# Four VectorE operations moved from ahead of the state update to behind it

### Which function is being tuned?

```python
def step(S, inp):                       # 128 chunks, one after another
    qi, ki, vi, ei = inp
    kh = jnp.einsum('bchd,bhde->bche', ki, S)
    target = vi - ki
    mu = jnp.mean(kh, -1, keepdims=True)
    rstd = jax.lax.rsqrt(jnp.var(kh, -1, keepdims=True) + EPS)
    kh_hat = (kh - mu) * rstd
    g = w * kh_hat + b - target
    gw = g * w
    v_new = (gw - jnp.mean(gw, -1, keepdims=True) - kh_hat * jnp.mean(gw * kh_hat, -1, keepdims=True)) * rstd
    A = jnp.where(tri, jnp.einsum('bchd,bshd->bhcs', qi, ki), 0.0) * jnp.transpose(ei, (0, 2, 1))[:, :, None, :]
    qh = jnp.einsum('bchd,bhde->bche', qi, S) - jnp.einsum('bhcs,bshe->bche', A, v_new)
    o = qi + _ln(qh, w, b)
    S = S - jnp.einsum('bchd,bche->bhde', ki * ei[..., None], v_new)
    return (S, o)
...
og = o * jax.nn.sigmoid(gate.reshape(B, T, H, Dh))
og = og * jax.lax.rsqrt(jnp.mean(og * og, -1, keepdims=True) + EPS)
o = og.reshape(B, T, D) * norm_w
return o @ Wo
...
# feed-forward, weights rounded to float8
gate = jax.nn.silu(_quantized_matmul(x, gate_w, gate_scale))
up = _quantized_matmul(x, up_w, up_scale)
return _quantized_matmul(gate * up, down_w, down_scale)
```

### What does the change do?

In VectorE's program alone, the two f products of the first feed-forward round of a step (ffn_f, chunk 1) and its low part (ffn_fl, chunk 2) go from ahead of scan_state to behind it, and so does the transpose to ogT (post_ogT, chunk 6). In chunk 1 f now follows tail_x1 (even steps) and precedes x_stats (odd steps); in chunk 2 fl follows pair_xl (odd steps) and prep_kss; in chunk 6 the transpose is the first operation behind scan_state.

```diff
                     if j == 1 and scan and t > 0:
                         prep_thR(t, s)
-                    if j == 1 and 0 in ffn:
-                        ffn_f(*ffn[0])
                     if j == 2 and post:
                         post_n(t - 1, o)
-                    if j == 2 and 0 in ffn:
-                        ffn_fl(*ffn[0])
...
                     if j == 6 and post:
                         post_on(t - 1)
-                        post_ogT(t - 1)
                     if j == 7 and prep:
                         prep_rR(t + 1, o)
                     if scan:
...
                     if j == 1:
                         if tail and not s:
                             tail_x1(t - 2)
+                        if 0 in ffn:
+                            ffn_f(*ffn[0])
                         if norm and s:
                             x_stats(t + 2)
...
                         if prep:
                             prep_kss(t + 1)
+                        if 0 in ffn:
+                            ffn_fl(*ffn[0])
...
                     if j == 6:
+                        if post:
+                            post_ogT(t - 1)
                         if prep:
                             prep_bx(t + 1)
                         if fin:
```

### Where does the old version spend its time?

One profiled execution on the slowest core, in us unless ns is written; L12 is line 12 of the kernel. 1 busy time (PEld: TensorE's weight loads), 2 busy tenths in 40 slices (PEclk: granted clock), 3 DMA queues, 4 the chain that ended last, 5 costly groups with the idle time before them and its releaser, 6 DMA issues.

```text
span 911.0 us, 22854 instructions
## 1 busy us (share of the span) xinstructions
PE 796.7 (87%) x8260; PEld 562.6 (62%) x8260; DVE 673.5 (74%) x2695; ACT 500.8 (55%) x1330; POOL 486.5 (53%) x858
## 2 busy tenths in 40 slices
PE   5767666777988999999999999999999999889795
PEld 2444343535756676767667676766666757677594
DVE  2587887878777787878887888778777877766332
ACT  1657575665765556564647465656465555523231
POOL 4355546546465464656465656565655556536222
PEclk9776878779889999999999999999999999989898
DMA  8011121121110001000100010000100010001000
GB/s 265 13 47 59 36 66 40 44 63 36 59 36 1 26 2 47 2 25 2 48 2 25 1 32 18 25 2 2 47 3 24 3 47 2 2 1 47 1 24 23
DMA packets 16720, 28.47 MB, mean 31 GB/s; under 512 B 3520, under 2 KB 3520, under 8 KB 16608
## 3 DMA queue, kind: packets, MB, share of 16 engines
q1 hardware_dynamic: 16608, 27.02, 9.5%
HBM read 22.82 MB, written 4.19 MB: 30 GB/s over the span
## 4 chain that ended last, share of the span: by engine, by line
PE 60%; DVE 15%; POOL 9%; ACT 8%; issue 6%; DMA 1%; SPq 0%; POOLq 0%; DVEq 0%; ACTq 0%
PE bank L556 17%; PE bank L398 16%; PE bank L589 8%; PE bank L539 4%; PE bank L516 4%; POOL rho L1003 3%; PE bank L405 3%; PE bank L493 3%; ACT BDk L758 2%; PE bank L502 2%; PE bank L524 2%; DVE work L1284 1%; PE bank L419 1%; PE bank L425 1%; DVE f L1361 1%
## 5 line engine op out<-in xcount | busy, mean ns | idle before, releaser
L1003 POOL TENSOR_TENSOR rho<-sy,cst 128x2 f32<-128x2 f32 x128 | 89.6, 700 | 248.9 <-DVE sy L1257 248.9
L516 PEld LDWEIGHTS bank<-VX,BDkR 128*64 128x64 f32 x1024 | 46.9, 144 | 96.6 <-issue 55.0
L516 PE MATMUL bank<-VX,BDkR 128*64 128x64 f32 x1024 | 58.4, 237 | 51.5 <-DVE VX L1293 49.8
L1300 DVE TENSOR_TENSOR SQ<-SQ,bank 128x128 f32<-128x128 f32 x128 | 36.7, 286 | 85.2 <-PE bank L516 84.3
L589 PE MATMUL bank<-DW,fh 128*128 128x512 f32 x192 | 82.1, 428 | 1.5 <-DVE fl L1367 1.5
L772 ACT ACTIVATE BDkR<-kR,cst 128x128 f32<-128x128 f32 x256 | 81.5, 399 | 0.0
L758 ACT ACTIVATE BDk<-bank 32x256 f32<-32x256 f32 x124 | 46.6, 376 | 62.0 <-DVE kR L1202 54.3
L813 ACT ACTIVATE qhR<-bank 128x64 f32<-128x64 f32 x128 | 28.3, 221 | 94.3 <-PE bank L524 93.7
L589 PE MATMUL bank<-DW,fl 128*128 128x512 f32 x192 | 76.7, 400 | 0.0
L1084 POOL TENSOR_TENSOR fl<-f,fh 128x512 fp32r<-128x512 f32 x32 | 45.7, 1427 | 52.2 <-ACT fh L705 31.5
L1279 DVE SCALAR_TENSOR_TENSOR work<-work,rho,rR 128x32 f32<-128x32 f32 x256 | 53.1, 249 | 25.7 <-POOL rho L1003 25.2
(11 more groups left out here) (154 smaller groups left out, 2149.7 us busy)
## 6 DMA issues: line engine op xcount, KB each, us to landing
xt<-in_x SPq DMA_DIRECT2D x16, 256.0 KB, 2.8
x<-in_x SPq DMA_DIRECT2D x16, 256.0 KB, 2.9
out<-x SPq DMA_DIRECT2D x16, 256.0 KB, 2.0
yb<-in_gate_w SPq DMA_DIRECT2D x12, 256.0 KB, 2.7
yb<-in_up_w SPq DMA_DIRECT2D x12, 256.0 KB, 2.7
yb<-in_down_w SPq DMA_DIRECT2D x12, 256.0 KB, 2.7
Wk<-in_wk SPq DMA_DIRECT2D x1, 1024.0 KB, 8.3
Wv<-in_wv SPq DMA_DIRECT2D x1, 1024.0 KB, 9.9
```

The lines of the kernel that those rows point to most:

```text
L516: ins = mm(dS[p, e], bdkr[:, gh, j % 4, p], VX[:, e], start=True, stop=True, skip_group_check=True)
L1003: tt(dst, src, cst[:, C_NH:C_NH + n], ALU.pow).then_inc(*one)
```

### What were the times without the change?

| | |
|---|---|
| median of 3 runs | 910.83 us (908.21 to 913.09) |
| the profiled execution | 913.09 us, span 911.0 us |
| PE busy | 796.7 us (87%) |
| DVE busy | 673.5 us (74%) |
| ACT busy | 500.8 us (55%) |
| POOL busy | 486.5 us (53%) |
| DVE idle ahead of the addition to S (L1300), for PE | 84.3 us, 85 of 128 times |
| PE idle ahead of L516, for VX | 85.1 us (weight loads and matmuls), 45 times |
| PE idle ahead of L493, for S | 4.5 us, 10 times |

### Faster or slower?

The edit cost 1.1% of the run time.

The kernel with the change takes 920.03 us (median of 4 runs, 917.28 to 921.45) against 910.41 us for the kernel before (4 runs, 908.21 to 913.09): a ratio of 1.0107, 95% interval 1.0076 to 1.0138. It is slower by 9.6 us.

What follows compares the result with a forecast made beforehand. The prediction took the mid-kernel to be bound by a ring through TensorE, VectorE and GpSimd, where only delays to VX or S count. Terms of 3.4, 3.6 and 0.5 us made 7.5, less about 1: 917.3 us, range 911.5 to 922.0.

Steps and rivals of the forecast that it cites:

- f and fl in even steps: Chunks 1 to 3 of even steps: f and fl moved behind S mostly fit into idle time, costing perhaps 0.5 us in all.
- a deduction: Whole kernel: about 1 us taken off the 7.5 us sum of losses, for waits that overlap.
- Nothing is gained ahead of S: Chunks 2 and 6: VectorE already idled 1.30 and 0.91 us for TensorE's update, so freed time brings S no earlier.
- fl costs its whole length in five odd steps: Chunk 3 statistics, odd steps 5 to 13: no idle time ahead, so fl's 0.68 us falls wholly on VX, 3.4 us.
- The transpose costs about 3.6 us over six odd steps: Chunk 7, odd steps: the 0.71 us transpose delays VX, y normalization and qh's release, about 3.6 us after some slack.
- the whole ring: Each mid-kernel chunk: TensorE reads state, VectorE and GpSimd build VX, TensorE makes the update, VectorE adds it to S.
- The other side: First third: if S bounds it, earlier S(6) and S(1) repay odd-step losses, staying at 911 us; within 0.5% had chance 0.29.

### Why was the prediction right, and which term was mis-sized?

The kernel got slower, 910.4 to 920.0 us, and the forecast was 917.3 us with a range of 911.5 to 922.0 us. The direction, the mechanism and the places of the odd steps were right. One term, f and fl in even steps, came out six times as large as said, a deduction should not have been made, and a gain in step 4 was not foreseen.

**The cause.** VectorE works through its instructions in order. Ahead of the addition to S it waits for TensorE's update anyway, so what stood there was free; behind S it has to get to the next chunk's statistics, from which VX and TensorE's next update hang. The four moved operations went from places that were free in nearly every step to places that lie in the chain wherever the next statistics, or the S after them, have no idle time ahead of them. For the transpose this is shown by exchange: with the transpose alone moved the kernel took 914.4 us against 911.2 us, and with the transpose moved just as late but one statistic of similar length taken out from behind S, it took 909.6 us. For f and fl it rests on where the time is lost, and on TensorE not waiting for f or fl before the last chunk is done.

**Nothing is gained ahead of S: right from step 5 to step 14, wrong in step 4.** The wait of VectorE for TensorE's update grew from 84.3 to 100.9 us, as the time freed there was only waited. In step 9, 1.30 us of idle time ahead of S became 1.83 us in chunk 2, and 0.91 us became 1.67 us in chunk 6. In chunk 2 of step 4, fl took 1.75 us with no idle time between it and S; with fl alone moved S came 1.56 us sooner there, and with everything moved 0.77 us sooner. In step 15, too, S had no idle time ahead of it in chunks 1 and 6: it came 0.74 and 0.64 us sooner there, of which the next chunks lost 0.50 and 0.64 us again.

**fl costs its whole length in five odd steps, 3.4 us: right.** With fl alone moved, chunk 3 of steps 5, 7, 9, 11 and 13 took 0.60 or 0.61 us longer each, 3.0 us together. It is 0.08 us less per step than the 0.68 us that fl takes: operations that follow each other on VectorE overlap by about that much in the trace (fl starts at 516.86 us, the next one at 517.46 us).

**The transpose costs about 3.6 us over six odd steps: right in place, a little high.** With the transpose alone moved it was 0.53 or 0.54 us in chunk 7 in five steps with some 0.05 us behind them, about 3 us, and next to nothing in the sixth (step 15, where chunk 6 won what chunk 7 lost). In even steps the idle time of 0.75 us ahead of the statistics of chunk 7 took it in, as said.

**f and fl in even steps cost 0.5 us in all: the step that failed.** With all moved it is 0.5 us or more in each even step: 0.50, 0.52, 0.85, 0.50 and 0.60 us in steps 6 to 14, which make 3.0 us. The forecast said that both operations mostly fit into slack there. That holds for fl by itself (0.00 us in four of five even steps), but not for f, and not for both. With f alone moved an even step lost 0.40 us, because fl, which stayed ahead of S of chunk 2, left no idle time there. With both moved fl is out of that way, but f's delay meets it in the next chunk. The kernel after in step 8:

```profile
462.65 0.85 DVE L1361 SCALAR_TENSOR_TENSOR f<-bank,us,f 128x256 f32<-128x256 f32 x2
463.42 0.23 DVE L1257 BATCH_NORM_STATS2 sy<-bank 128x6 f32<-128x68 f32 x1
...
465.84 0.19 POOL L1012 TENSOR_TENSOR nb_f<-nm_f,rs_f 128x1 f32<-128x1 f32 x1
...
466.06 0.81 ACT L835 ACTIVATE xn<-x,nb_f,rs_f 128x512 f32<-128x512 f32 x1 [1.89 <-POOL nb_f L1012]
...
466.59 0.29 DVE L1300 TENSOR_TENSOR SQ<-SQ,bank 128x128 f32<-128x128 f32 x1
...
466.78 0.58 ACT L736 ACTIVATE xn_dv_rT<-bank 128x512 f32<-128x512 f32 x1
...
467.39 0.69 DVE L1186 TENSOR_REDUCE kss<-xn_dv_rT 128x16 f32<-128x512 f32 x1 [0.52 <-ACT xn_dv_rT L736]
...
471.22 0.31 PEld L516 LDWEIGHTS bank<-VX,BDkR 128*64 128x64 f32 x8 [0.48 <-DVE VX L1293]
```

f delays the statistics of chunk 2 (L1257). GpSimd takes the power of those statistics first and does the tail's norm behind it, so nb_f comes later; ScalarE waits for nb_f and gets to the square of k (L736) later; kss, a sum of that square (L1186), which started 0.40 us behind S of chunk 2 in the kernel before, starts 0.80 us behind it, and fl stands behind kss. The delay went around through three engines' queues and met fl again in chunk 3, where VX had only 0.51 us of slack. Of the loss, 0.15 us comes ahead of that, in chunk 2: the late VX with the next operation behind it, which ends just ahead of S. That the detour makes the 0.35 us of chunk 3 is read from the trace; no kernel was run that breaks it alone. Timed, f alone cost 4.0 us, of which its places in the trace show 2.3 us; where the rest comes from stays open.

**About 1 us was taken off for waits that overlap: wrong.** The losses do not overlap; each shifts the whole ring. From the end of step 4 to the end of step 15 the additions to S fell 8.8 us behind, about 3 us each for fl in odd steps, the transpose, and f and fl in even steps. Timed apart, f, fl and the transpose cost 4.0, 1.6 and 3.2 us, 8.7 us together before rounding; all at once they cost 9.6 us. That 8.8 and 9.6 us are so near is in part luck: S was 1.55 us behind at the end of step 2 and 0.16 us ahead at the end of step 4, and the work behind the last chunk took 2 us less after the change.

**The other side, that the first third, where the weights are rounded, gives it back by an earlier S in chunks 1 and 6: did not happen.** With the transpose alone moved, step 2 won 0.65 us in chunk 6 and lost 0.64 us in chunk 7: an earlier S is followed by statistics that are just as late. What came back there was chunk 2 of step 4, 0.77 us.

### What carries over to other kernels?

In a recurrence that passes through several in-order engines, each engine has two kinds of gaps in a turn, and only those whose idle time ends with a wait for another engine take extra work for free: read the idle time ahead of each instruction of the chain, and put side work where it is. A move's price is put together at the place it goes to, and what it wins at the place it leaves: with idle time ahead of the chain's instruction, as in nearly every turn here, that is nothing. Take both times the number of turns, and look at the turns that differ from the rest: here one instruction took 1.75 us in a single turn where it takes 0.68 us in the others, and moving it won back 0.8 us. If two operations go into neighbouring turns, don't use each slack by itself: the first may have spent the second's, even by way of other engines.

### What did the runs show of the hardware that was not expected?

The exact places of L1300 differ by up to 1.9 us between kernels at the end of step 0, where no instruction has moved yet, and in step 1 jumps of up to 0.6 us follow that answer to no moved instruction. From step 5 to step 14 places that the edit doesn't touch agree to 0.05 us. Two jumps of some 1.5 us in steps 3 and 4 go with the granted TensorE clock. Chunk 6 of step 3 took 9.56 us at a mean clock of 0.64 in the kernel before and 8.04 us at 0.79 in the kernel with the change. Chunk 6 of step 4 took 6.86 us at 1.00 in the kernel before and 8.43 us at 0.80 with f alone moved. The stretch around the latter by windows (TensorE, weight loads, VectorE, ScalarE and GpSimd busy, then the granted clock), with f alone moved:

```profile
287.00:297.00 10.00, 8.74 (x126) 7.63 (x124) 5.50 (x25) 7.88 (x24) 5.36 (x11) 0.83 0.01 2
```

and in the kernel before:

```profile
287.00:297.00 10.00, 8.73 (x138) 6.65 (x136) 6.84 (x34) 9.33 (x29) 6.49 (x13) 1.00 0.01 3
```

A granted clock of 1.00 is 2.4 GHz; 0.83 is a mean over a stretch that was partly at 1.2 GHz. Four of the same L556 matmuls took 1.02 us in the one (from 292.55 us) and 0.63 us in the other (from 291.50 us). TensorE had the same waits ahead of it in both, 0.64 us for qh and 0.62 or 0.63 us for bt, so why the clock fell in only one isn't settled. The Trainium skill (TensorE: Matmul & The Clock Gate, section HAM oscillation — how this bites in real kernels) tells of the clock falling behind gaps of TensorE; one of these two traces has a fall behind such gaps, and the other has the same gaps without it. Over the drain behind the last chunk the granted clock was 0.92 before and 0.96 after, and the 8.65 us by which the last L1300 was late had become 6.6 us in the span; that the clock made all of these 2 us isn't shown. So a comparison of single spans can hide 2 us, where the places of one repeated instruction show the change to some hundredths of a microsecond as long as the clock is the same.
